# A mixture-of-experts block whose slots are filled by gathers from an inverted table and whose rows are summed by accumulating transfers

**Trace summary.** One profiled execution on the slowest core, in us unless ns is written; L12 is line 12 of the kernel. 1 busy time (PEld: TensorE's weight loads), 2 busy tenths in 40 slices (PEclk: granted clock), 3 DMA queues, 4 the chain that ended last, 5 costly groups with the idle time before them and its releaser, 6 DMA issues.

```text
span 2363.4 us, 37052 instructions
## 1 busy us (share of the span) xinstructions
PE 2006.2 (85%) x13127; PEld 1708.1 (72%) x13128; DVE 1415.6 (60%) x3224; ACT 1019.4 (43%) x1798; POOL 262.8 (11%) x267
## 2 busy tenths in 40 slices
PE   5159999999995999999999999760999999999770
PEld 5148888888884777877778777660788888888560
DVE  6335665566555868668577685652455555665352
ACT  1045666656463433333334343210655665665420
POOL 1720000000002100101001000037000000000424
PEclk6579999999997999999999999955999999999895
DMA  6242221222112000000000000014222122221204
GB/s 261 99 149 81 98 98 44 71 98 98 58 68 66 19 9 9 18 0 18 10 7 18 0 0 1 1 45 146 78 90 89 44 71 80 98 98 57 72 31 140
DMA packets 95354, 150.12 MB, mean 64 GB/s; under 512 B 9583, under 2 KB 76678, under 8 KB 94068
## 3 DMA queue, kind: packets, MB, share of 16 engines
q1 hardware_dynamic: 83008, 116.46, 14.5%
q0 software_dynamic: 12288, 32.91, 4.4%
HBM read 98.84 MB, written 51.15 MB: 63 GB/s over the span
## 4 chain that ended last, share of the span: by engine, by line
PE 69%; DVE 12%; issue 11%; POOL 3%; ACT 1%; another core or an unknown queue 1%; SPq 1%; DMA 1%; DVEq 0%; POOLq 0%
PE bank L574 32%; PE bank L324 13%; PE bank L326 7%; PE bank L641 5%; PE bank L665 4%; DVE wide L1329 2%; POOL halves L469 2%; PE bank L555 2%; PE bank L710 1%; DVE wide L1331 1%; DVE wide L1301 1%; PE bank L714 1%; DVE wide L1315 1%; DVE halves L1357 1%
## 5 line engine op out<-in xcount | busy, mean ns | idle before, releaser
L574 PE MATMUL bank<-halves 128*128 128x512 f32 (+2 forms) x3744 | 769.3, 366 | 30.3 <-DVE temp L1164 16.9
L574 PEld LDWEIGHTS bank<-halves 128*128 128x128 f32 x3744 | 647.3, 190 | 138.2 <-issue 30.0
L324 PE MATMUL bank<-halves 128*128 128x512 f32 (+1 forms) x1352 | 479.0, 398 | 15.5 <-DVE halves L1357 11.4
L326 PE MATMUL bank<-halves 128*128 128x256 f32 (+1 forms) x1352 | 378.3, 280 | 0.0
L828 ACT ACTIVATE temp<-bank,bias_now 128x512 f32<-128x512 f32 (+1 forms) x312 | 200.3, 642 | 370.4 <-PE bank L574 348.0
L1164 DVE SCALAR_TENSOR_TENSOR temp<-bank,bias_fc,temp 128x512 f32<-128x512 f32 (+1 forms) x312 | 216.0, 692 | 229.0 <-ACT temp L828 223.4
L324 PEld LDWEIGHTS bank<-halves 128*128 128x128 f32 (+1 forms) x1352 | 251.2, 186 | 81.1 <-DVE halves L1357 13.3
L641 PE MATMUL bank<-halves 128*128 128x512 f32 x1152 | 287.3, 401 | 2.0 <-DVE halves L1294 2.0
L1171 DVE TENSOR_TENSOR halves<-temp,halves 128x512 fp32r<-128x512 f32 (+1 forms) x312 | 198.0, 635 | 126.9 <-ACT halves L781 122.2
L326 PEld LDWEIGHTS bank<-halves 128*128 128x128 f32 (+1 forms) x1352 | 252.7, 187 | 0.4
L641 PEld LDWEIGHTS bank<-halves 128*128 128x128 f32 x1152 | 212.6, 189 | 50.5 <-DVE halves L1294 2.4
(11 more groups left out here) (157 smaller groups left out, 2112.9 us busy)
## 6 DMA issues: line engine op xcount, KB each, us to landing
expert_out<-rows SPq DMA_DIRECT2D x144, 128.0 KB, 1.7
wide<-in_L_ffn_w_c_fc SPq DMA_DIRECT2D x16, 1024.0 KB
wide<-in_L_ffn_w_gate SPq DMA_DIRECT2D x16, 1024.0 KB
wide<-in_L_ffn_w_c_proj SPq DMA_DIRECT2D x16, 1024.0 KB
wide<-expert_in SPq DMA_DIRECT2D x32, 512.0 KB
expert_in<-halves SPq DMA_DIRECT2D x9, 1024.0 KB
x<-in_L_attn_x SPq DMA_DIRECT2D x4, 1024.0 KB, 9.3
out_x<-x SPq DMA_DIRECT2D x32, 128.0 KB
```

The costliest lines, as they stand in the source:

```text
L324: nc.tensor.matmul(out_, a[0][:, k, of], v[:, k].rearrange("p a n -> p (a n)"), start=(k == 0), stop=False, skip_group_check=True)
L326: ins = nc.tensor.matmul(out_[:, 0:C], a[1][:, k, of], v[:, k, 0, :], start=False, stop=(k == last), skip_group_check=True)
L574: m = pe.matmul(bank[at + b][:, 0:w], a[:, kc, j * P:(j + 1) * P], v[:, kc, 0:w], start=(i == 0), stop=(i == len(ps) - 1))
```

**Timings so far.**

- median of 3 runs: 2359.89 us (2352.76 to 2364.06)
- profiled execution, its own time: 2365.15 us
- span of the profile: 2363.4 us
- TensorE matmul busy: 2006.2 us, 85% of the span
- VectorE busy: 1415.6 us, 60%
- ScalarE busy: 1019.4 us, 43%
- GpSimd busy: 262.8 us, 11%
- granted TensorE clock, mean: 0.919 of full speed
- moved from and to DRAM: 98.84 MB read, 51.15 MB written

**Computes.**

```python
x = x + 0.5 * ffn(layernorm(x));  x = x + attention(layernorm(x));  x = x + 0.5 * ffn(layernorm(x))

def ffn(x):                                           # cap = int(1.2 * 2 * 4096 / 8) = 1228
    logits = x @ router_w + router_b
    top, ei = top_k(logits, 2);  probs = softmax(top)
    pos = place of the pick in its expert's queue     # all first picks, then all second picks
    buf[ei, pos] += x                                 # pos >= cap is dropped
    h = buf @ w_c_fc + b_c_fc;  g = buf @ w_gate + b_gate
    o = silu(h * g) @ w_c_proj + b_c_proj
    return sum over the two picks of probs * o[ei, min(pos, cap - 1)]
```

**Modification.** A pick's slot is now a column (a tile of 128 slots) and a low part. One-hot matrices of both are multiplied on TensorE (`invert`), which gives for each of the 10 x 8 tiles of slots the pick that fills each slot. `xn` is stored to DRAM plainly, and each group's rows are gathered from there by indirect transfers on GpSimd. A slot's weight comes from a gathered row of weights and is picked out on VectorE (`weigh_slots`); each output tile is scaled by it and added by an indirect, accumulating transfer to the rows in DRAM (`sum_rows`, a copy of the input, in the first block; the output in the second). Picks beyond the capacity are added by 16 plain accumulating transfers from a matrix product in each last expert (`add_dropped`, `copy_job`, `add_jobs`). After the first block `x` is loaded back. The short group's up products stand in the middle of the first group's, and its down products come first; the first three steps of a route change places with the choices. The scatters, the clearing of `expert_in`, `expert_out` and its stores and gathers are gone.

```diff
+GROUPS = [(0, 512), (1024, CAP - 1024), (512, 512)]
+BUF = [0, 1, 1]
+DOWN = [1, 0, 2]
...
+TILE_OF = [(n, i) for n in DOWN for i in range(len(GROUP_TILES[n]))]
+SLOT_TILES = [GROUPS[n][0] // P + i for n, i in TILE_OF]
+Y_TILES = len(SLOT_TILES)
+COLS = E * Y_TILES
+RING = 4
+JOBS = 16
...
+EARLY, SHORT, LATE = HJ // 2, HJ // 2 + HJ, 2 * HJ
+UNIT_OF = ([(0, j) for j in range(HJ // 2)] + [(1, j) for j in range(HJ)] +
+           [(0, j) for j in range(HJ // 2, HJ)] + [(2, j) for j in range(HJ)])
+ALL_UP = [LATE, SHORT, UNITS]
...
-        expert_in = nc.dram_tensor("expert_in", (ROWS, C), F32, kind="Internal").ap()
-        expert_out = nc.dram_tensor("expert_out", (ROWS, C), F32, kind="Internal").ap()
+        xn_rows = nc.dram_tensor("xn_rows", (T, C), F32, kind="Internal").ap()
+        sum_rows = nc.dram_tensor("sum_rows", (T, C), F32, kind="Internal").ap()
+        weight_rows = nc.dram_tensor("weight_rows", (P, 2 * PICKS), F32, kind="Internal").ap()
...
+        last_rows = nc.dram_tensor("last_rows", (E, C), F32, kind="Internal").ap()
...
+        matches = [hots(*where, COLS) for where in
+                   [(flat_x, 320 * (n % 2), QT) for n in range(QUARTERS)] + [(flat_x, 0, 16), (temp, 0, 16)]]
+        by_low = [hots(*where, P) for where in
+                  [(flat_x, 640 + 512 * n, QT) for n in range(QUARTERS)] + [(wide, 6144, 16), (wide, 7168, 16)]]
+        by_column = hots(flat_x, 2688, PICKS, 2 * COLS)
+        weighted = part(flat_x, 0, RING, C)
+        dropped = part(flat_x, 1024, TILES, E)
...
+        last_table = part(flat_x, 1536, SUPER, C)
...
+        staged = part(flat_x, 4096, 8, 2 * C)
+        weight_row = part(flat_x, 4096, Y_TILES, 2 * PICKS)
+        pick_match = part(flat_x, 5376, Y_TILES, PICKS)
...
-            for at in range(0, ROWS, CLEAR):
-                n = min(CLEAR, ROWS - at) // CLEAR_ROWS
-                sp.dma_start(expert_in[at:at + n * CLEAR_ROWS, :].rearrange("(p a) c -> p (a c)", a=CLEAR_ROWS),
-                             as_f32(halves[0:n, 0:CLEAR_ROWS * C])).then_inc(cleared, 16)
...
+            def store_xn(r, q):
+                sp.wait_ge(xn_made, r * TILES + (q + 1) * QT)
+                sp.dma_start(xn_rows[q * QT * P:(q + 1) * QT * P, :].rearrange(tok, p=P),
+                             xn[:, q * QT:(q + 1) * QT, :]).then_inc(xn_stored, 16)
...
+            def store_last(r, e):
                 u = r * E + e
-                sp.wait_ge(y_copied, u * Y_TILES + t + 1)
...
-                sp.dma_start(expert_out[bass.ds(at, m), :], y_sb[0:m, t % 2, :]).then_inc(y_stored[t % 2], 16)
+                sp.wait_ge(y_summed, u * Y_TILES + 2)
+                sp.dma_start(last_rows[bass.ds(e, 1), :], y_sb[CAP - 1 - 1024 - P:CAP - 1024 - P, 1, :]).then_inc(last_stored, 16)
+            def load_table(r):
+                sp.wait_ge(last_stored, (r + 1) * E * 16)
+                sp.wait_ge(table_cleared, r + 1)
+                for n in range(SUPER):
+                    for m in range(SUPER):
+                        at = 32 * n + E * m
+                        sp.dma_start(last_table[at:at + E, m, :], last_rows[:, :]).then_inc(table_loaded, 16)
...
+                store_last(r, e)
+                if last:
+                    load_table(r)
+                if last and r == 0:
...
-                    store_y(r, e, t)
+                    stage_attention(4, s_split, E * UNITS)
                 if not last:
-                    load_rows(r, e + 1, 0)
...
-                if not last:
+                    sp.wait_ge(y_begun, (u + 1) * Y_TILES)
                     load_bias(r, e + 1)
...
-                quarter = (r + 1) * TOPK * QT * 16
...
+                for q in range(QUARTERS):
+                    store_xn(r, q)
+                sp.wait_ge(xn_stored, (r + 1) * QUARTERS * 16)
+                sp.wait_ge(xn_turned, r * NSUP + 6)
                 stage_fc(r, 0)
-                sp.wait_ge(scattered[2], quarter)
                 stage_proj(r, 0)
-                sp.wait_ge(scattered[3], quarter)
-                load_rows(r, 0, 0)
-                load_rows(r, 0, 1)
+                if r == 0:
+                    sp.dma_start(sum_rows[:, :], x_in[0]).then_inc(rows_begun, 16)
+                sp.wait_ge(weights_made, r + 1)
+                for half in range(2):
+                    sp.dma_start(weight_rows[:, half * PICKS:(half + 1) * PICKS], weights[:]).then_inc(weights_stored, 16)
                 load_bias(r, 0)
                 with sp.Fori(0, E - 1) as e:
                     expert(r, e, False)
                 expert(r, E - 1, True)
-            with sp.Fori(0, TILES) as i:
-                sp.wait_ge(combined, TILES + i + 1)
-                sp.dma_start(out[0, bass.ds(i * P, P), :], x[:, bass.ds(i, 1), :].rearrange("p a c -> p (a c)")).then_inc(stored, 16)
-            sp.wait_ge(stored, TILES * 16)
+                all_added(r)
+                if r == 0:
+                    for s in range(NSUP):
+                        i = s * SUPER
+                        sp.dma_start(x[:, i:i + SUPER, :],
+                                     sum_rows[i * P:(i + SUPER) * P, :].rearrange(tok, p=P)).then_inc(x_back, 16)
+                        sp.wait_ge(x_back, (s + 1) * 16)
...
+            def by_pick(r, n):
+                picks = chunk(n)
+                pool.wait_ge(matched, r * CHUNKS + n + 1)
+                nc.gpsimd.tensor_tensor(by_column[:, picks, COLS:2 * COLS], matches[n],
+                                        pick_ranks[:, picks].unsqueeze(2).to_broadcast([P, QT, COLS]),
+                                        ALU.mult).then_inc(by_pick_made, 1)
+            def gather_rows(r, e, n):
+                u = r * E + e
+                buf = BUF[n]
+                if u or n == 2:
+                    pool.wait_ge(xg_turned, u * NG + (-2, 0, 2)[n])
+                for i in range(len(GROUP_TILES[n])):
+                    col = e * Y_TILES + GROUPS[n][0] // P + i
+                    pool.indirect_dma_start(xg[buf][:, i, :], None, xn_rows,
+                                            bass.IndirectOffsetOnAxis(ap=x_index[:, col:col + 1], axis=0)
+                                            ).then_inc(xg_loaded[buf], 16)
+            def gather_weights(r, e):
+                u = r * E + e
+                wait_past(pool, slot_weighed, u)
+                for i in range(Y_TILES):
+                    col = e * Y_TILES + i
+                    pool.indirect_dma_start(weight_row[:, i, :], None, weight_rows,
+                                            bass.IndirectOffsetOnAxis(ap=row_index[:, col:col + 1], axis=0)
+                                            ).then_inc(weight_got, 16)
+            def add_rows(r, e, tiles):
+                u = r * E + e
+                for t in tiles:
+                    col = e * Y_TILES + SLOT_TILES[t]
+                    n, i = TILE_OF[t]
+                    m = GROUP_TILES[n][i][1]
+                    pool.wait_ge(y_weighted, u * Y_TILES + t + 1)
+                    pool.indirect_dma_start((sum_rows, out[0])[r],
+                                            bass.IndirectOffsetOnAxis(ap=y_index[0:m, col:col + 1], axis=0),
+                                            weighted[0:m, t % RING, :], None, bounds_check=T - 1, oob_is_err=False,
+                                            compute_op=ALU.add).then_inc(y_added[t % RING], 16)
+            def landed(r, e, upto):
+                for b in range(RING):
+                    pool.wait_ge(y_added[b], ((r * E + e) * uses_in_ring(b) + len(range(b, upto, RING)) + 1) * 16)
+            def add_jobs(r):
+                for n in range(JOBS):
+                    i = JOB_TILES[n]
+                    pool.wait_ge(job_copied[n % 2], r * JOBS // 2 + n // 2 + 1)
+                    pool.dma_start((sum_rows, out[0])[r][i * P:(i + 2) * P, :].rearrange(tok, p=P),
+                                   staged[:, n % 8, :].rearrange("p (a c) -> p a c", c=C),
+                                   accum_op=ALU.add).then_inc(job_added[n % 8], 16)
+                for n in range(8):
+                    pool.wait_ge(job_added[n], (r + 1) * JOBS // 8 * 16)
...
             for r in range(2):
-                for n, (k, first, tiles) in enumerate(BLOCKS):
-                    pool.wait_ge(slots_made, r * len(BLOCKS) + n + 1)
-                    if r == 0 and n == 0:
-                        pool.wait_ge(cleared, CLEARS * 16)
-                    for i in range(first, first + tiles):
-                        j = k * TILES + i
-                        pool.indirect_dma_start(expert_in,
-                                                bass.IndirectOffsetOnAxis(ap=write_slot[:, j:j + 1], axis=0),
-                                                xn[:, i, :], None, bounds_check=ROWS - 1,
-                                                oob_is_err=False).then_inc(scattered[i // QT], 16)
-                def gather(into, k, i, landed):
-                    j = k * TILES + i
```

(250 more changed lines are left out.)

326 lines of the change are left out of this document (152 added, 174 removed).

**Effect.** Run time went up by 10.1%.

The changed kernel took 2595.19 us (median of 9 runs, 2584.13 to 2606.83) against 2358.22 us for the kernel before (10 runs): 1.101 times as long, with a 95% interval of 1.099 to 1.104. The change made the kernel 237 us slower.

What follows compares the result with a forecast made beforehand. Three stretches were taken as bound by GpSimd's indirect transfers and their DMAs, not TensorE: 2360 - 65 - 28 - 35 - 10 + 24 + 10 = 2256 us. The forecast was 2250 us, range 2190 to 2315, with 0.9 for faster.

Steps and rivals of the forecast that it cites:

- forecast savings: Outside the experts' loop: 65 us at the end, 28 second route, 35 first route, 10 between first experts and attention.
- the allowance for the experts' loop: Experts' loop: 1.5 us an expert, 24 in all, since the last group's gather stands behind the previous expert's last additions.
- the jobs: Each route's last expert: sixteen accumulating jobs standing before its additions, allowed 10 us.
- thirty indirect transfers: Experts' loop: thirty an expert at 1.28 us are 38 us of GpSimd, which fits beside TensorE's 60.45 of 62.00 us.
- behind the last matmul up: Kernel's end: accumulating rows as they appear leaves a scaling, one issue and a landing, some 8 us; about 65 us less.
- from the start of attention to the second route's experts: Second route: 60 us from last slots to the experts' first matmuls become 32, saving 28 us.
- between the first experts and attention: Between first experts and attention: rounds of gathers become one reload, 10 us less.
- in the first route: Start of the first route's experts: no longer behind the scatters, which also wait for the clearing of slots; 35 us less.
- the 62-us expert without its short group: Experts' loop: an expert without the short group keeps TensorE busy 60.45 of 62.00 us.
- The rival that was named: Experts' loop: slow-landing additions stall the four-tile ring 12 us an expert, jobs cost 30 a route; 2474 us; slower given 0.07.

**Why the prediction was wrong.**

The forecast was 2250 us, some 110 faster; the kernel took 2595, 237 slower. Most of the forecast savings were there, and the step that failed is the allowance for the experts' loop: 1.5 us an expert, 24 in all, and 10 for the jobs, with the argument that thirty indirect transfers fit into an expert's time on GpSimd. The runs show 336 us in place of these 34.

**The savings held, but for the first route.** One kernel keeps the new slot table, the gathers of rows, the scaling, the additions and the new output path, has the order of before and the right flag, and leaves out the jobs and the gathers of weight rows after each route's first expert. It took 2258.8 us, 101 less than before on the same chip. Its stages are shorter than those of before by 115 us outside the experts: 67 behind the last matmul up, where 65 were forecast, 27 from the start of attention to the second route's experts, where 28 were, 7 between the first experts and attention, where 10 were, for which the forecast gave no row, and 13 in the first route, where 35 were. In that route the changed kernel too has 32 us from slots to experts, but its last slots came at 100.5 us instead of 90.7, and only 54 us lay behind them before. Some 12 us of the 115 are lost again in the experts: those of the first route took 584 us instead of 565, those of the second 600 instead of 608, and no run parts this further.

**The loop cost 336 us instead of 34.** Putting the parts back one at a time, from 2258.8 us to 2595.2:

| put back | time, us | cost, us |
|---|---|---|
| (nothing: order of before, with additions) | 2258.8 | |
| order of groups and units | 2407.3 | 148 |
| gathers of weight rows | 2475.3 | 68 |
| jobs of the last experts | 2514.2 | 39 |
| the flag of the short group | 2595.2 | 81 |

How the middle is shared depends on the sequence: in the order of before the gathers cost 172 us and the order then adds 45. Order and gathers cost 217 us together, and undoing one of them gave back 45 or 68. That is the main cause, two thirds of the 336 us: the new order and the gathers of weight rows, each of which makes TensorE stand and then run at a lower clock. The runs show that their costs overlap, not how.

- *The order.* The forecast took nothing for it. The short group was moved between the halves of the first one, and where it is left out, VectorE's branch must finish the four units before it first. Without any of the new transfers, TensorE idled 61.8 us in seven experts instead of 19.6, and its granted clock fell from 0.98 to 0.94. Of the idle time 20.2 us end at that branch. The rest is not explained: 17.0 us have no releaser in the trace, and an expert that fills its short group, and so has no such branch in its way, also idled 8.3 us where it had idled 1.2.
- *The gathers.* They did fit on GpSimd: it was busy 36.8 us of an expert of 92.7. The cost appeared on other engines. While 18 gathers were issued in 23 us, TensorE reported a unit to ScalarE 9.7 us after the unit's last matmul, had gaps of 1.5 us within a tile, and ran at a granted clock of 0.50 for 3.4 us after the stall. Counting an engine's busy time against its slack said nothing of this.
- *The flag.* The diff showed it: the flag that says whether an expert has rows in its short group compares with `GROUPS[0][0]`, which is now the start of the first group, 0, so every expert with a row has a "last group". The forecast quoted the 62-us expert without its short group as if it stayed. Nine of sixteen experts computed it now (4608 matmuls up instead of 3744). Mending that one index gave 81 us back; the same fault in the kernel before cost 136.
- *The jobs* cost 39 us, not 10.

The price of the gathers could be read before the change. In the last expert of the kernel before, GpSimd gathers 24 times in a row, from 2187.83 to 2218.44 us. One window of that time holds 23 of them; then ScalarE's two waits without a releaser in it, and TensorE's two waits that followed from them (us in total, times, longest):

```profile
wide<-expert_out,read_slot POOLq DMA_INDIRECT x23
...
2204.08 0.69 ACT L828 ACTIVATE temp<-bank,bias_now 128x512 f32<-128x512 f32 x1 [5.36 <-remote]
...
2221.61 0.69 ACT L828 ACTIVATE temp<-bank,bias_now 128x512 f32<-128x512 f32 x1 [14.17 <-remote]
...
PE bank L574 <- DVE temp L1164: 16.9, 2, 12.2
```

That is 0.7 us of TensorE for a gather. At this price the 140 gathers of weight rows that the change puts into the loop come to some 100 us, an estimate; in the order of before they cost 143 without additions beside them and 172 with them.

**The rival that was named did not happen.** It was that accumulating transfers land slowly and their ring of four tiles stalls VectorE and TensorE by 12 us an expert. In the kernel after, no wait of VectorE or TensorE ends with an addition; GpSimd waits for VectorE (392.8 and 391.6 us in the two routes). With additions alone put in, the kernel took 24 us more in the order of before and 15 in the changed one, and that includes a short group more that the second route then fills, some 15 us by estimate from the flag's 136 us for nine; the first route was no longer. This is so though each addition took GpSimd 1.7 us and not the 1.28 reckoned with. The rival's time of 2474 was nearer for other reasons.

Open is why TensorE's reports come late. They come when the gathers have landed, and the profile names no releaser on the core. The Trainium skill, page "Runtime: NRT & Kernel Launch", section "Instruction fetch mechanics", says that each engine streams its instructions by a DMA queue of its sequencer, and that a taken branch out of the fetched window stalls it. The trace speaks against that here: between 206 and 660 us of the run with gathers alone, in which TensorE reports 7 to 12 us late in five experts, the DMA queues of kind "instruction" moved nothing that was recorded. No run issues the same gathers one by one, so that their standing in a row is what costs is not shown either.

**What to carry to other kernels.**

When a diff renumbers or reorders groups, follow every place that indexes them, flags above all, and compare instruction counts first: 4608 against 3744 matmuls told of the fault before any wait was read. Compare them between experiments too: leaving out the additions took 96 matmuls with it. A branch that leaves work out still makes the engines finish what is ahead of it; in this kernel TensorE waited 4 us at such a branch, once it stood in the middle. Transfers that GpSimd issues in a row are to be charged to the engines that run beside them, and the trace before may hold their price. Where two causes overlap, both must be undone in one run before either is dismissed.

**What was not expected of the hardware.**

- Ten gathers of 128 rows of 512 bytes an expert, issued together with eight gathers of the next expert's rows, cost 143 us over the 14 experts that have them, 10 us each, in stalls of engines that take no part in them: ScalarE's waits without a releaser rose from 38.1 to 143.8 us. In the one looked at, the semaphore that TensorE sets for ScalarE was 9.7 us behind TensorE's last matmul. Ten accumulating transfers an expert, which wait for one tile each and so come spread out, cost at most 24 us, although GpSimd spends 1.7 us on one against 1.0 on a gather.
- After a stretch in which TensorE was busy 6.57 of 14.05 us, it ran the next 3.36 us at a granted clock of 0.50, 1.2 of its 2.4 GHz, and then at full clock again.
